# A vision transformer block with routed experts on one core: gate selection, order of mask and gate loads, and the place of small VectorE work

## The diff under test

Four edits go together.

- Expert choice: the maximum of 1/(1 + exp(-z)) is found as the minimum of 1 + exp(-z) (`gden`); the marks compare with that, and one reciprocal over the 48 minima of a row gives the gates at the end.
- Order: the turn of the one-hots and the copy of the masks move from the end of `D_ORDER` to between query/key jobs 11 and 12; SP loads the first masks before it reads the gates back; the gates' DRAM layout is row by row, so that the store is 111 rows of 192 bytes and each load 111 runs of 96 bytes (before: 32-byte pieces and 592 runs of 16 bytes a load). GpSimd copies the gates before its second conversion of value weights, not behind it.
- Query gates: `row_sum` on VectorE ends with the reciprocal; GpSimd multiplies by the query gates at the head of `probabilities`.
- VectorE's late work: the low part of each pair's result moves one step earlier (`OT_LO_AT`), the first three products to steps 27, 27 and 29 (before: 28, 29 and 30), and the output weights' unit 4 is converted on VectorE in the loop of products instead of on GpSimd.

```diff
-        D_ORDER += [("qk", n) for n in range(7, 4 * C2)]
+        D_ORDER += [("qk", n) for n in range(7, 12)] + [("mask", 0)] + [("qk", n) for n in range(12, 4 * C2)]
...
-        OT_LO_AT = [from_step(c, 15) for c in range(C2 - 1)]
-        OE_HI_AT = [8, 12, 22, 25, 28]
-        OE_LO_AT = [9, 13, 23, 26, 29]
+        OT_LO_AT = [from_step(c, 14) for c in range(C2 - 1)]
+        OE_HI_AT = [8, 12, 22, 24, 26]
+        OE_LO_AT = [9, 13, 23, 25]
+        NPL = len(OE_LO_AT)
+        GX_AT = [27, 27, 29]
...
-            sp.dma_start(gate_rows.rearrange("(g r) x -> r g x", r=R),
-                         gqry[:].rearrange("r g a c -> r g (a c)")).then_inc(gate_out, 16)
+            sp.dma_start(gate_rows, gqry[:].rearrange("r a g c -> r (a g c)")).then_inc(gate_out, 16)
...
+            sp.wait_ge(mask_out, 16)
+            mask_load(0)
             sp.wait_ge(gate_out, 16)
             for p_ in range(2):
-                sp.dma_start(gq[p_ * S:(p_ + 1) * S], gate_rows[0:T, p_ * C2:(p_ + 1) * C2].rearrange(
-                    "(i s) c -> s i c", s=S)).then_inc(gate_in, 16)
-            sp.wait_ge(mask_out, 16)
-            mask_load(0)
+                part = slice(p_ * G * C2, (p_ + 1) * G * C2)
+                sp.dma_start(gq[p_ * S:(p_ + 1) * S],
+                             gate_rows[:, part].rearrange("(i s) x -> s i x", s=S)).then_inc(gate_in, 16)
...
+            pool.wait_ge(sm["gtop_ready"], 1)
+            pool.tensor_copy(gqry[:], gtop[:].rearrange("r g (c a) -> r a g c", a=2)).then_inc(sm["gates_ready"], 1)
+            pool.tensor_copy(gkey[:], gtop[:].rearrange("r g (c a) -> r c g a", a=2)).then_inc(sm["gates_ready"], 1)
             ve_lo(1)
-            pool.wait_ge(sm["onehot_ready"], G // GT)
-            pool.tensor_copy(gqry[:], gtop[:].rearrange("r g (c a) -> r g a c", a=2)).then_inc(sm["gates_ready"], 1)
-            pool.tensor_copy(gkey[:], gtop[:].rearrange("r g (c a) -> r c g a", a=2)).then_inc(sm["gates_ready"], 1)
...
             def probabilities(c):
+                pool.wait_ge(sm["sum_ready"], c + 1)
+                if c == 0:
+                    pool.wait_ge(sm["pads_ready"], 3)
+                    pool.wait_ge(gate_in, 32)
...
+                pool.tensor_tensor(rs2[:, c % 2].rearrange("p (g i) -> p g i", i=GI),
+                                   sm2[:, c % 2].rearrange("p (g i) -> p g i", i=GI),
+                                   gq[:].rearrange("p i (g c) -> p g i c", c=C2)[:, :, :, c],
+                                   ALU.mult).then_inc(sm["rs_ready"], 1)
                 pool.wait_ge(sm["rs_ready"], c + 1)
...
-                step("gchain", dve.reciprocal(gt.rearrange("p a b -> p (a b)"), z.rearrange("p g x -> p (g x)")))
-                step("gchain", dve.tensor_reduce(top, gt, AX, ALU.max))
-                step("gchain", dve.tensor_tensor(eq, gt, bcast(top, 2, NE), ALU.is_equal))
+                step("gchain", dve.tensor_reduce(least, z, AX, ALU.min))
+                step("gchain", dve.tensor_tensor(eq, z, bcast(least, 2, NE), ALU.is_equal))
...
-                dve.tensor_tensor(rs2[:, c % 2], sm2[:, c % 2], gq[:, :, c], ALU.mult).then_inc(sm["rs_ready"], 1)
+                step("schain", dve.tensor_reduce(sm2[:, c % 2, 0:B], pe2[:, c % 2], AX, ALU.add))
+                dve.reciprocal(sm2[:, c % 2, 0:B], sm2[:, c % 2, 0:B]).then_inc(sm["sum_ready"], 1)
...
+            dve.reciprocal(gtop[:].rearrange("p g h -> p (g h)"),
+                           gden[:].rearrange("p g h -> p (g h)")).then_inc(sm["gtop_ready"], 1)
...
-                if n >= NJ - 1 - NGR and n < NJ - 1:
-                    masked(n - (NJ - 1 - NGR))
+                for k in at(n, GX_AT):
+                    masked(k)
...
-                if k in (8, 12, 16):
-                    oe_lo(NOR + (k - 8) // 4)
+                if k in (4, 8, 12, 16):
+                    oe_lo(NPL + (k - 4) // 4)
```

More of the change, by code:

```diff
@@ L188, in vit_block @@
         ez = sbuf(last, "ez", [R, G, NH2 * NE])
-        gate = sbuf(last, "gate", [R, G, NH2, NE])
+        gden = sbuf(last, "gden", [R, G, NH2])
         gtop = sbuf(last, "gtop", [R, G, NH2])
         gkey = sbuf(last, "gkey", [R, C2, G, 2])
-        gqry = sbuf(last, "gqry", [R, G, 2, C2])
+        gqry = sbuf(last, "gqry", [R, 2, G, C2])
         geq = sbuf(last, "geq", [R, GT, NH2, NE])
@@ L199, in vit_block @@
         mx2 = sbuf(last, "mx2", [2 * S, 2, B])
-        sm2 = sbuf(last, "sm2", [2 * S, 2, B])
-        rs2 = sbuf(last, "rs2", [2 * S, 2, B])
-        gq = sbuf(last, "gq", [2 * S, B, C2])
+        sm2 = sbuf(last, "sm2", [2 * S, 2, G * GI])
+        rs2 = sbuf(last, "rs2", [2 * S, 2, G * GI])
+        gq = sbuf(last, "gq", [2 * S, GI, G * C2])
         prob = sbuf(last, "prob", [2 * S, 2, TP])
@@ L689, in _ @@
                     x2_hi(n)
+                elif kind == "mask":
+                    mask_columns()
                 elif kind == "gate":
@@ L1324, in qk2_job, with turn_onehot @@
                 ins.then_inc(sm["qk2_ps"], 1)
+            def turn_onehot():
+                pe.wait_ge(sm["onehot_ready"], G // GT)
+                pe.wait_ge(sm["ez_ready"], 1)
+                dst = ps[0:NH2 * NE, 0, :].bitcast(BF16)
+                for g in range(G):
+                    ins = pe.transpose(dst[:, g * (R + 1):g * (R + 1) + R],
+                                       onehot[:, g].rearrange("p a b -> p (a b)"), ident_bf[0:R, 0:R])
+                ins.then_inc(sm["onehot_ps"], 1)
             pe.wait_ge(sm["w2lo_ready"], 4)
@@ L1335, in _ @@
                     gate_job(n)
+                elif kind == "mask":
+                    turn_onehot()
                 elif kind == "out":
@@ L1341, in _ @@
                     qk2_job(n)
-            def turn_onehot():
-                pe.wait_ge(sm["onehot_ready"], G // GT)
-                pe.wait_ge(sm["ez_ready"], 1)
-                dst = ps[0:NH2 * NE, 0, :].bitcast(BF16)
-                for g in range(G):
-                    ins = pe.transpose(dst[:, g * (R + 1):g * (R + 1) + R],
-                                       onehot[:, g].rearrange("p a b -> p (a b)"), ident_bf[0:R, 0:R])
-                ins.then_inc(sm["onehot_ps"], 1)
             def value_job(n):
```

38 lines of the change are left out of this document (18 added, 20 removed).

## What the kernel has to compute

```python
def _L0_ffn_ref(x, w_q, w_k, w_gate, value_experts, output_experts):
    HEADS, DIM_HEAD, EXPERTS = (8, 64, 8)
    q = (x @ w_q).reshape(...)            # per head
    k = (x @ w_k).reshape(...)
    gates = sigmoid((x @ w_gate)...)      # (b, head, token, expert)
    sel = argmax(gates, axis=-1)
    gm = one_hot(sel) * gates
    values = einsum('bhne,ehdk,bnd->bhnk', gm, value_experts, x)
    attn = softmax(where(causal, finfo.min, q @ k.T * SCALE))
    out = einsum('bhij,bhjk->bhik', attn, values)
    out = einsum('bhne,ehkd,bhnk->bhnd', gm, output_experts, out)
    return out.sum(axis=1)
```

## Baseline

| what | us |
|---|---|
| median of three runs | 248.05 (246.63 to 249.02) |
| the profiled execution | 244.69 |
| its span, first to last instruction | 242.9 |
| busy: TensorE, VectorE, ScalarE, GpSimd | 211.0, 166.2, 97.5, 76.3 |

### One profiled run, no edit

One profiled execution on the slowest core, in us unless ns is written; L12 is line 12 of the kernel. 1 busy time (PEld: TensorE's weight loads), 2 busy tenths in 40 slices (PEclk: granted clock), 3 DMA queues, 4 the chain that ended last, 5 costly groups with the idle time before them and its releaser, 6 DMA issues.

```text
span 242.9 us, 5027 instructions
## 1 busy us (share of the span) xinstructions
PE 211.0 (87%) x2074; PEld 197.9 (81%) x2074; DVE 166.2 (68%) x272; ACT 97.5 (40%) x177; POOL 76.3 (31%) x74
## 2 busy tenths in 40 slices
PE   0155979999997999999599889999998999999995
PEld 0034769999884789999499889999887999999994
DVE  1779888663966787902246736717879869998882
ACT  3777859946772227653212612424250021100000
POOL 1141798000764344201325842625940000000000
PEclk9999999999999999999989999999999999999999
DMA  6997000000000020201589820400240002000003
GB/s 197 280 355 299 1 3 1 0 3 0 5 3 3 4 86 4 86 10 5 155 236 214 228 89 0 170 5 1 89 139 36 0 1 86 3 0 3 0 0 103
DMA packets 7116, 17.65 MB, mean 73 GB/s; under 512 B 2514, under 2 KB 3349, under 8 KB 6837
## 3 DMA queue, kind: packets, MB, share of 16 engines
q1 hardware_dynamic: 7093, 17.32, 23.8%
HBM read 16.65 MB, written 0.67 MB: 71 GB/s over the span
## 4 chain that ended last, share of the span: by engine, by line
PE 61%; DVE 22%; issue 5%; DMA 5%; SPq 3%; ACT 2%; POOL 1%; DVEq 0%; POOLq 0%
PE ps L257 15%; PE ps L259 14%; PE ps L258 14%; PE ps L1223 4%; DVE vT L1025 3%; PE ps L1380 3%; PE ps L1428 2%; DMA maskb<-mask_rows 2%; DVE rden L921 2%; SPq L390 2%; PE ps L1266 2%; DMA gate_rows<-gqry 2%; SPq L378 1%; DVE amax L769 1%; DVE stat L798 1%
## 5 line engine op out<-in xcount | busy, mean ns | idle before, releaser
L1060 DVE TENSOR_TENSOR gx<-maskb,oT 128x1184 fp32r<-128x1184 uint8 x32 | 45.1, 1429 | 5.6 <-PE ps L259 5.5
L1025 DVE COPY_PREDICATED vT<-maskb,ps 128x592 f32<-128x592 uint8 x28 | 23.2, 828 | 32.0 <-PE ps L259 23.1
L257 PE MATMUL ps<-x2hi,velo 128*128 128x296 f32 x128 | 40.5, 316 | 3.5 <-DVE vT L1025 3.5
L259 PE MATMUL ps<-x2hi,vehi 128*128 128x296 f32 x128 | 38.7, 302 | 0.0
L258 PE MATMUL ps<-x2lo,vehi 128*128 128x296 f32 x128 | 38.6, 302 | 0.0
L257 PE MATMUL ps<-gx,oelo 128*128 128x296 f32 x128 | 38.4, 300 | 0.0
L259 PE MATMUL ps<-gx,oehi 128*128 128x296 f32 x128 | 38.2, 299 | 0.0
L258 PE MATMUL ps<-gx,oehi 128*128 128x296 f32 x128 | 38.2, 298 | 0.0
L257 PEld LDWEIGHTS ps<-x2hi,velo 128*128 128x128 f32 x128 | 24.7, 193 | 4.2 <-DVE vT L1025 3.9
L258 PEld LDWEIGHTS ps<-x2lo,vehi 128*128 128x128 f32 x128 | 24.7, 193 | 0.0
L259 PEld LDWEIGHTS ps<-x2hi,vehi 128*128 128x128 f32 x128 | 24.6, 193 | 0.0
(11 more groups left out here) (148 smaller groups left out, 502.7 us busy)
## 6 DMA issues: line engine op xcount, KB each, us to landing
veraw<-value_w SPq DMA_DIRECT2D x8, 512.0 KB, 3.7
oeraw<-output_w SPq DMA_DIRECT2D x8, 512.0 KB, 3.6
maskb<-mask_rows SPq DMA_DIRECT2D x8, 296.0 KB, 8.0
xp<-x_rows SPq DMA_DIRECT2D x6, 336.0 KB, 8.4
wqraw<-w_qkv SPq DMA_DIRECT2D x1, 1280.0 KB, 12.3
w2raw<-w_qkgate SPq DMA_DIRECT2D x1, 1088.0 KB, 14.5
tw<-tok_weight SPq DMA_DIRECT2D x1, 768.0 KB, 7.1
out<-yo SPq DMA_DIRECT2D x4, 148.0 KB, 1.9
```

Source lines behind the costliest of these rows:

```text
L257: pe.matmul(o, llo, rhi, start=start, stop=False)
L259: return pe.matmul(o, lhi, rhi, start=False, stop=stop)
L1025: dve.copy_predicated(by_half(vT[:, c, 0:T]), by_half(maskb[:, c * NE + e]), ps[:, VB[n % 2]:VB[n % 2] + 2, 0:HALF]).then_inc(sm["sel_read ...
L1060: dve.tensor_tensor(gx[:, k % NGR].rearrange("p a b t -> p a (b t)"), bcast(maskb[:, k], 1, 2), oT[:, c].bitcast(F32), ALU.mult).then_inc( ...
```

## Measured

The edit saved 2.9% of the run time.

| | us |
|---|---|
| before, median of the 4 runs beside it | 248.54 (246.63 to 249.16) |
| changed, median of 4 runs | 238.78 (237.99 to 239.61) |
| ratio, 95% interval | 0.971 (0.966 to 0.976) |
| the profiled executions | 244.69 before, 238.19 after |
| their spans | 242.9 before, 236.1 after |

What follows compares the result with a forecast made beforehand. TensorE's matmul time plus five holes was taken to bound the second half; 4.61 + 1.67 + 1.92 = 8.2, less 0.3, gives 7.9 off the 248.05 median: forecast 240.2, own range 238.5 to 241.8, with rivals 237.2 to 244.6.

Steps and rivals of the forecast that it cites:

- the five holes: TensorE's only five waits from 95 us on; an edit was said to count only if it shortens one.
- Hole 1: TensorE's wait before value product 6 for mask-based selection: 3.17 us plus 1.44 of slow clock, all forecast to go, 4.61.
- The masks come earlier: Masks were said to wait behind gate reads in 16-byte runs; moved ahead, they land with at least 1.9 us cover.
- what is late next: Check of later loads after the 4.61 us gain: output weights feel it first, judged just covered before the first attend.
- rival C: Slower: GpSimd waits in its queue for gates loaded behind the masks, delaying a value conversion; 250 if 137, chance 0.03.
- 3 us on the chain: VectorE's gate arithmetic: without each 192-column reciprocal, the one-hots were forecast done at 100.5, 3 us sooner.
- Holes 2 and 3: TensorE waits before the first and third attends, from VectorE's multiply colliding with GpSimd conversions; forecast gain 1.46 + 0.21 = 1.67.
- hole 2: TensorE's 1.78 us wait ahead of the first attend, forecast to shrink to 0.32 with the multiply on GpSimd.
- Holes 4 and 5: TensorE waits before value product 31 and the last turn of values; earlier products were to remove both, 0.60 + 1.32 = 1.92.
- the port: VectorE's early products and GpSimd's last chain block each other on shared SBUF ports; loss taken as 0.3, bounds 0 to 1.9.
- Rival B: VectorE's early products shut GpSimd out, making the last turn of probabilities up to 1.9 late: about 241.8, chance 0.15.
- a hole ahead of the last turn of probabilities: One of three listed signs in the profile after that would show the prediction wrong; no size given.

Runs made afterwards that it cites:

- e1_masks_late: Changed kernel with the old order of masks (one-hots' turn last, gates read before masks), cheap choice and new gate layout kept: 239.02 us, ratio 0.972.
- b4_late_work: Kernel before with only the change's late VectorE work (early products, earlier low parts, output weights' unit 4 on VectorE): 248.73 us, ratio 1.004.
- b1_masks_first: Kernel before with one move, SP loading the first masks ahead of the two gate reads: 246.62 us, ratio 0.993.
- a1_old_layout: Changed kernel with the gates' old DRAM layout (592 runs of 16 bytes per read), masks still first, multiply on GpSimd: 239.88 us, ratio 0.973.
- b2_gate_layout: Kernel before with the gates' new DRAM layout alone, gates still read before masks, multiply still on VectorE: 241.10 us, ratio 0.977.
- e2_rs_on_vector: Changed kernel with the multiply by the query gates back on VectorE: 242.54 us, ratio 0.988.
- a2_old_choice: Changed kernel with the old expert choice, a reciprocal over 192 columns in each half: 240.84 us, ratio 0.973.
- e3_products_late: Changed kernel with the first three products back at steps 28, 29 and 30: 236.97 us, ratio 0.967.
- e4_prob_first: Changed kernel with GpSimd's last weight conversion behind its last probabilities and the first two products: 237.67 us, ratio 0.967; repeated 237.59, 0.961.

## Afterwards

### Why the prediction came out as it did

- **What bounds the kernel.** Right: what was gained, was gained in the five holes, but for some 0.2 us in each of the stretches from job 0 to 5, from job 14 to 21 and from job 21 to 28. The first goes with the new place of the turn of the one-hots (10.27 to 10.30 us with it, 10.43 in e1_masks_late). Versions with the old `OT_LO_AT` keep the second (16.87 to 16.91 us, against 16.62 to 16.66 in every version with the new one, b4_late_work among them). There the turn of probabilities used to wait for the low part; the prediction's list of five holes was short of waits of this size.
- **Hole 1, 4.61 us.** The size is right to the hundredth, and the steps to it held: the moved conversion holds SP, the masks leave at 104.9 and land under cover, the clock stays up. The account "The masks come earlier" was too simple. Masks first alone brings nothing (b1_masks_first), for then the gates are late for VectorE. The prediction asked "what is late next" of the weights' loads and, in rival C, of GpSimd, but did not see that it is the multiply's place on GpSimd that makes late gates harmless. Either the layout or the order is enough, if the multiply is off VectorE (e1_masks_late, a1_old_layout). With it on VectorE and the new layout, 1.02 us stay (b2_gate_layout, e2_rs_on_vector); with it there and the order alone, the whole hole stays (b1_masks_first).
- **The cheaper choice.** Its worth, 0.87 us at the turn of the one-hots, comes only with that turn's new place (a2_old_choice): in the kernel before, TensorE's timeline marks no wait ahead of the turn, at 105.20. The prediction's 3 us on the chain were cover that nothing needed.
- **Holes 2 and 3, 1.67 us.** 1.49 and 0.39 less the 0.2 above: the sizes were right, and so was the collision. But the move to GpSimd is not the only way out of it: in b2_gate_layout hole 2 closed by a shift in time alone. In the new timing the multiply on VectorE would cost 5.3 us in three places (e2_rs_on_vector), so this edit carries more than its own term.
- **Holes 4 and 5, less the port.** Here the prediction failed, in one step: "The rows show VectorE waiting, so I take 0.3, bounds 0 to 1.9". Rival B's mechanism happened, at 1.64 instead of 0.3, and with it one of the prediction's own signs of being wrong, a hole ahead of the last turn of probabilities. The times that went into it were near (the first product ready at 168.57, forecast 169.1; GpSimd's multiply at 169.00, forecast 169.0), and VectorE did wait first, for the conversion. But when that ended, each of the two products came ahead of one of GpSimd's next two instructions. The rows of before showed who waits while a GpSimd pass runs, and not who is next after it. e3_products_late and e4_prob_first take the collision away from either side, and the hole goes with it; a chain of GpSimd that is too long by itself is ruled out by its 0.25 and 1.18 in both.
- **The sum.** From profile to profile 6.5 came instead of 7.9: 1.2 less from holes 4 and 5 with the port term, 0.4 from the stretch ahead of job 0, 0.3 from outside the span, against 0.5 of small gains. The median fell by 9.8 all the same. The clocks of the four runs of the kernel before are not on record, but their times, 246.63 to 249.16, are those of executions at 0.986 and less, where its profile had 0.993. That 240.2 lies near 238.8 is thus partly luck, two errors that offset each other. Over all 43 executions of before beside the experiments (median 246.9) and the ten of the changed kernel (239.0) the difference is 7.9, the forecast's number, but that mixes clocks: at the same mean clock it is 5.6 or 5.8.
- **The range.** The two reasons given for the forecast's own range, 0 to 1.9 for the port and 1.5 either way, make some 238.4 to 243.3 and not 238.5 to 241.8. The measured 238.78 lies near the lower end of both.

### What to carry to other kernels

When a load is put ahead of another in a queue, look up who reads the one that is now behind, and what stands behind that reader on its engine: here the move brought nothing alone (b1_masks_first), and all of hole 1 where the reader had also gone to an engine with time (a1_old_layout). Where VectorE and GpSimd work on SBUF in the same microseconds, put their instructions one behind the other by a semaphore (e4_prob_first: 1.7 us) and don't count on who will win. A sum made from one profile goes with that profile's clock; compare stage by stage before believing a median.
